# A chunked state update in the delta rule: one compact addition with its blocks copied by two engines, GpSimd's additions divided, and one activation moved

## The chip, the cores and the metric

The kernel runs on one core of a Trainium2 chip. The metric is the device time of one execution in microseconds (us), lower is better. The engines of the core are named as the profile names them: PE (TensorE, matrix products and transposes), DVE (VectorE), ACT (ScalarE), POOL (GpSimd) and SP (SyncE, which only issues DMAs here). They run side by side and meet at semaphores. PSUM is the memory that PE writes, SBUF the one that all engines read. POOL works on SBUF alone.

## The reference

Two layers over x of 8 sequences of 256 tokens of 128 features. Each is a normalisation, an attention and a feed-forward part, with residuals. The change lies in the attention of the first layer, a delta rule with 4 heads of 32 features in chunks of 32 tokens, and in the statistics that a gate reads:

```python
def step(S, inp):
    q_i, k_i, u_i, w_i = inp
    attn_local = jnp.where(incl_lower, q_i @ jnp.swapaxes(k_i, -1, -2), 0.0)
    u_t = u_i - w_i @ S
    o_i = q_i @ S + attn_local @ u_t
    return (S + jnp.swapaxes(k_i, -1, -2) @ u_t, o_i)
S, out = jax.lax.scan(step, S0, xs)          # 256 / 32 = 8 chunks
...
def _stats(x):
    return jnp.stack([x.mean(-1), x.var(-1), jnp.abs(x).mean(-1), jnp.sqrt(jnp.sum(x * x, -1))], -1)
stats = jnp.concatenate([_stats(f_short), _stats(f_long), _stats(delta), _stats(v)], -1)
```

`f_short` and `f_long` are causal filters of v, `delta` is the output of the scan. The statistics and x pass a small network, whose softmax weighs the four streams. After it come an expert feed-forward part (two of eight experts per sequence) and the second layer.

## The kernel before

The kernel is written by hand, engine by engine: each engine has one list of instructions in program order, with its waits. No scheduler moves anything. What comes first on an engine holds up all that stands behind it there.

**The scan.** The eight chunks (n from 0 to 7 in the code, "chunk n" below) run in turn. The state of a head is a 32 x 32 matrix. `Sbd` holds it as a 128 x 128 block diagonal matrix (4 heads) for each of the 8 sequences, in two copies that alternate with n; its zeros are written once by POOL (L1080). For chunk n PE does, in this order:

- w S (L1798), after `state_done` n; DVE then subtracts it from U (L1490, `u_corrected`);
- q S (L1804), after `chunk_out_done` n;
- the increment k^T u into the PSUM tile `psS` (L1811), after `u_corrected`; it is laid out compactly, 128 partitions x 4 x 2 x 32;
- the local part A u (L1823), then `chunk_out_in_ps`;
- a piece of the gate's product with x (L1830), which ACT copies out (L892).

DVE does for chunk n: the correction L1490; an odd job from the table `between` (chunk 1: `gate_logit`, L1431 to L1434; chunk 3: `top_two`, L1438 to L1442); `delta_stats` of the chunk before (L1408, L1409, and L1411 after ACT's square of that chunk, L899); the state update; and the chunk's output (L1507, `chunk_out_done`). The state update is four instructions, one per head, because each head is a block of 32 partitions: L1502 reads the old block of `Sbd` and the increment in PSUM and writes the new block (for chunk 0 a plain copy, L1504).

**ACT** does ahead of the scan's first square two passes over the whole short stream, Square (L881) and Abs (L882), each 128 x 2048. Then, in each chunk, it copies the gate piece (L892) and squares the output (L899). In chunk 1 it does the expert softmax's Exp (L888), with a table load.

**POOL** sums four tensors over 32 features in pairwise additions, `tree_sum`, L1087: widths 16, 8, 4, 2, 1 over 64 rows, five dependent instructions per tree, so 20 in all; the first is 128 x 1024. The trees run beside the scan. Then POOL does a few small steps of the routing (L1105 to L1111).

**After the scan** DVE and ACT finish the statistics, PE transposes them (L1848) and multiplies them with `w1s` (L1879). SP loads `w1s` and a second copy of x after the last chunk's output (L985, L986), each with a semaphore of its own: PE waits for the first, POOL (L1126) for the second.

Of the kernel before, what the change touches and what calls it, by code (L numbers as in the profile page):

```python
# [39 lines left out]
ALU = mybir.AluOpType  # L40
ACT = mybir.ActivationFunctionType
# [41 lines left out]
def attention_mix_kernel(nc, inp, out):  # L83
    ctx = ExitStack()
    with ctx:
# [175 lines left out]
        zeros_done = sem("zeros_done")  # L261
# [31 lines left out]
        w1s_in = sem("w1s_in")  # L293
# [26 lines left out]
        x_again_in = sem("x_again_in")  # L320
# [549 lines left out]

        def heads(ap):
            return ap.rearrange("p g (h d) -> p (g h) d", d=DH)
# [5 lines left out]
        def scalar_gates_and_experts(act):  # L878

            act.wait_ge(short_done, 1)  # L880
            act.activation(square_of[2], SRC[STREAM_ORDER[2]], ACT.Square).then_inc(squares_done, 1)  # L881
            act.activation(short_abs, SRC[STREAM_ORDER[2]], ACT.Abs).then_inc(squares_done, 1)  # L882

            for n in range(NCH):
# [4 lines left out]
                gs = slice(BH * n, BH * n + BH)  # L889
                if n < PIECES_INSIDE:  # L890
# [8 lines left out]
                act.activation(delta_sq[:, gs, :], delta_sl[:, gs, :], ACT.Square).then_inc(squares_done, 1)  # L899
            act.wait_ge(stats_done, 4)  # L900
# [55 lines left out]
        def _(sp):  # L956
# [24 lines left out]
            def load_experts(b):  # L981
                for i in range(TOPK * b, TOPK * b + TOPK):
                    if i == 0:
                        sp.wait_ge(chunk_out_done, NCH)
                        sp.dma_start(w1s, inp["w1s"]).then_inc(w1s_in, 16)  # L985
                        sp.dma_start(xres, inp["x"]).then_inc(x_again_in, 16)  # L986
# [18 lines left out]
        def _(pool):  # L1005
# [74 lines left out]
            pool.memset(Sbd[:], 0.0).then_inc(zeros_done, 1)  # L1080

            def tree_sum(values, sums, column):

                w = DH // 2
                while w:
                    to = sums[:, :, 0:w] if w > 1 else stats[:, :, column:column + 1]
                    pool.tensor_tensor(to, values[:, :, 0:w], values[:, :, w:2 * w], ALU.add).then_inc(trees_done, 1)  # L1087
# [13 lines left out]
            pool.wait_ge(squares_done, 4)  # L1101
# [22 lines left out]
            pool.wait_ge(x_again_in, 16)  # L1124
# [146 lines left out]
        def _(dve):  # L1271
# [132 lines left out]
            def delta_stats(n):  # L1404
# [5 lines left out]
                dve.wait_ge(squares_done, 5 + n + (n == NCH - 1))  # L1410
# [67 lines left out]
            dve.wait_ge(zeros_done, 1)  # L1478
# [7 lines left out]
            for n in range(NCH):  # L1486
# [8 lines left out]
                if n < NCH - 1:  # L1495
                    dve.wait_ge(dS_in_ps, n + 1)
                    for h in range(H):
                        hs = slice(DH * h, DH * h + DH)
                        old, new = (Sbd[hs, i % 2].rearrange("p (bh q) x -> p q bh x", q=Q4)[:, :, :, hs]
                                    for i in (n, n + 1))  # L1500
                        if n:
                            ins = dve.tensor_tensor(new, old, psS[hs], ALU.add)  # L1502
                        else:
                            ins = dve.tensor_copy(new, psS[hs])  # L1504
# [91 lines left out]
        def _(pe):  # L1596
# [196 lines left out]
            for n in range(NCH):  # L1793
                if n:
                    pe.wait_ge(state_done, n)
# [226 lines left out]
```

## Time and profile before

| | |
|---|---|
| time before, median of 3 runs | 444.42 us (443.14 to 444.78) |
| the profiled execution: its own time | 444.17 us |
| its span, first to last instruction | 442.4 us |
| busy share: PE / DVE / ACT / POOL | 84% / 66% / 57% / 42% |
| chain that ended last, by engine | PE 67%, ACT 14%, DVE 9%, POOL 4%, issue 4%, DMA 2% |
| mean granted PE clock | 0.911 of full speed |
| the scan, first increment to the transposes of the statistics | 148.2 to 190.4 us |

The span is the time from the first to the last instruction; the execution's own time is 1.8 us longer. All rows below are of this one execution, in us from the start of the span. Busy shares are means over stages of different kinds; what an edit in one stage is worth is read from that stage's rows: which engine waited last, and for whom. "issue" as a releaser is idle time in which an engine waited for nothing that the profile shows.

### The profile page before, as it was taken

The numbers are of one execution on the slowest core, as the hardware profiler recorded it, in microseconds if no ns is written. First come the engines' busy times: TensorE is split into PE (matmuls) and PEld (weight loads), VectorE is DVE, ScalarE is ACT, GpSimd is POOL, SyncE is SP. The second block draws the span as 40 slices with busy tenths as digits, with TensorE's granted clock in tenths as the row PEclk, the third lists the DMA queues.
The fourth block names the chain that finished last, engine by engine and source line by source line (L and its number), as shares of the span: only waits on it lengthen the run. The fifth ranks groups of instructions, "written<-read, shape, count | busy, mean of one in ns | idle before, by whom it ended". The sixth has DMA issues, their size and how long they took to land.

```text
span 442.4 us, 11724 instructions
## 1 busy us (share of the span) xinstructions
PE 372.2 (84%) x4875; PEld 272.2 (62%) x4875; DVE 290.9 (66%) x513; ACT 250.4 (57%) x401; POOL 184.4 (42%) x209
## 2 busy tenths in 40 slices
PE   0846846768998898978799999977999999999894
PEld 0433545767997776741488887864566666656552
DVE  4795249999948868856476722167877777786311
ACT  1457587868577821246643853410777676676771
POOL 3920081991053795054033897644444524200100
PEclk9978955898999958867889999999899999999999
DMA  7980000003000000080204433222122222220000
GB/s 213 222 157 1 3 3 1 1 7 91 1 1 4 5 4 4 4 309 0 90 7 133 167 114 113 56 56 55 50 56 60 56 67 61 55 61 14 16 13 13
DMA packets 41346, 25.94 MB, mean 59 GB/s; under 512 B 20532, under 2 KB 38477, under 8 KB 41165
## 3 DMA queue, kind: packets, MB, share of 16 engines
q1 hardware_dynamic: 39013, 24.20, 20.4%
q10 hardware_dynamic: 2280, 0.99, 0.9%
q8 instruction: 38, 0.62, 0.6%
q14 instruction: 15, 0.12, 0.1%
HBM read 16.53 MB, written 1.05 MB: 40 GB/s over the span
## 4 chain that ended last, share of the span: by engine, by line
PE 67%; ACT 14%; DVE 9%; POOL 4%; issue 4%; DMA 2%; POOLq 0%; ACTq 0%; DVEq 0%
PE ps L575 7%; PE ps L548 7%; PE ps L1913 6%; PE ps L1896 6%; PE ps L563 5%; PE ps L1742 3%; PE ps L518 2%; POOL arena L1049 2%; PE ps L1628 2%; PE ps L1725 2%; PE ps L535 2%; PE ps L1778 2%; PE ps L1823 1%; PE ps L1909 1%; DVE arena L690 1%
## 5 line engine op out<-in xcount | busy, mean ns | idle before, releaser
L690 DVE TENSOR_REDUCE arena<-ps 128x2 f32<-128x512 f32 x128 | 82.6, 685 | 24.8 <-PE ps L548 24.2
L629 ACT ACTIVATE arena<-ps 128x512 f32<-128x512 f32 x128 | 71.9, 600 | 26.0 <-PE ps L563 21.0
L548 PE MATMUL ps<-arena 96*128 96x256 bf16 x256 | 48.8, 277 | 3.7 <-DVE arena L690 3.6
L563 PE MATMUL ps<-arena 99*128 99x256 bf16 x256 | 48.0, 275 | 1.2 <-DMA arena<-arena 1.0
L575 PE MATMUL ps<-arena 128*9 128x256 f32 x512 | 33.7, 380 | 1.3 <-ACT arena L629 1.0
L548 PEld LDWEIGHTS ps<-arena 96*128 96x128 bf16 x256 | 20.8, 99 | 21.1 <-DVE arena L690 13.2
L563 PEld LDWEIGHTS ps<-arena 99*128 99x128 bf16 x256 | 24.2, 99 | 7.9 <-ACT arena L629 2.5
L1378 DVE TENSOR_TENSOR hT<-arena 128x62 f32<-128x62 f32 (+15 forms) x31 | 27.8, 896 | 1.1
L1118 POOL TENSOR_SCALAR arena<-arena,gall 128x512 f32<-128x512 f32 x10 | 18.5, 1851 | 21.2 <-DMA arena<-in_experts 21.2
L1380 DVE TENSOR_TENSOR arena<-arena,hT 128x62 f32<-128x62 f32 (+15 forms) x31 | 24.2, 781 | 1.1
L735 POOL TENSOR_SCALAR arena<-arena 128x32 bf16<-128x32 f32 x8 | 2.4, 300 | 49.7 <-DVE arena L690 49.7
L1087 POOL TENSOR_TENSOR arena<-arena 128x1024 f32<-128x1024 f32 (+4 forms) x20 | 20.2, 1011 | 3.6 <-ACT arena L1262 2.1
L1896 PE MATMUL ps<-xnT,arena 128*128 128x256 f32 x80 | 21.5, 392 | 0.0
L575 PEld LDWEIGHTS ps<-arena 128*9 128x9 f32 x512 | 10.9, 90 | 15.2 <-ACT arena L629 4.4
L1628 PE MATMUL ps<-ident,arena 128*128 128x128 f32 x64 | 12.9, 386 | 7.6 <-ACT arena L1161 5.4
L927 ACT ACTIVATE arena<-ps,arena 128x256 f32<-128x256 f32 x24 | 10.1, 470 | 15.0 <-PE ps L1896 15.0
L1068 POOL TENSOR_TENSOR y<-y,arena 128x2040 f32<-128x2040 f32 (+1 forms) x2 | 8.7, 4344 | 22.4 <-DVE arena L1380 22.4
L1049 POOL TENSOR_TENSOR arena<-arena,X 128x2040 f32<-128x2040 f32 x1 | 4.5, 4514 | 31.4 <-ACT X L1185 31.4
L1628 PEld LDWEIGHTS ps<-ident,arena 128*128 128x128 f32 x64 | 11.6, 205 | 9.0 <-issue 8.8
L1823 PE MATMUL ps<-arena 32*32 32x32 f32 x512 | 15.0, 210 | 2.2 <-issue 1.9
L1742 PE MATMUL ps<-wm,arena 128*128 128x128 f32 x128 | 15.8, 277 | 1.3 <-ACT arena L1232 1.3
L1742 PEld LDWEIGHTS ps<-wm,arena 128*128 128x128 f32 x128 | 15.3, 192 | 2.1 <-ACT arena L1232 1.7
(331 smaller groups left out, 905.5 us busy)
## 6 DMA issues: line engine op xcount, KB each, us to landing
arena<-arena SPq DMA_DIRECT2D x176, 32.0 KB
arena<-in_experts SPq DMA_DIRECT2D x10, 514.0 KB, 4.6
arena<-in_frev SPq DMA_DIRECT2D x16, 256.0 KB, 5.1
we<-in_experts SPq DMA_DIRECT2D x6, 514.0 KB, 4.6
X<-in_x SPq DMA_DIRECT2D x2, 512.0 KB, 5.2
arena<-arena SPq DMA_DIRECT2D x16, 64.0 KB, 2.0
y<-in_x SPq DMA_DIRECT2D x1, 1024.0 KB, 4.9
out_dram<-k_sl SPq DMA_DIRECT2D x8, 128.0 KB, 1.9
```

The costliest lines, as they stand in the source:

```text
L548: ins = pe.matmul(ps_first[:, u % 2, L * t:L * t + L], KT[0:PAD_ROWS, b % 3, h, P * t:P * t + P], QT[0:PAD_ROWS, b % 3, h, :], start=True, ...
L563: ins = pe.matmul(ps_scores[:, u % 3, L * t:L * t + L], KT[0:PAD_ROWS + MROWS, b % 3, h, P * t:P * t + P], QT[0:PAD_ROWS + MROWS, b % 3, h ...
L575: ins = pe.matmul(ps_out[32 * jj:32 * jj + DS + 1, :], V1[:, b % 5, t, head_of(4 * g + jj), :], E1[:, (4 * g + jj) % 8, t, :], start=(t == ...
L629: act.activation(E1[:, u % 8].rearrange("p t q -> p (t q)"), ps_scores[:, u % 3, :], ACT.Exp, scale=DS ** -0.5).then_inc(l1_exp_done, 1)
L690: dve.reduce_max(row_max[:, b % 2, :, h], ps_first[:, u % 2, :].rearrange("p (t k) -> p t k", t=2), axis=AX.X).then_inc(l1_max_done, 1)
L1087: pool.tensor_tensor(to, values[:, :, 0:w], values[:, :, w:2 * w], ALU.add).then_inc(trees_done, 1)
L1378: link(dve.tensor_tensor(t, bc(A_prob[:, s, :, w:].rearrange("p q c -> p c q"), 3, w), bc(G[:, s, :, 0:w], 1, m), ALU.mult))
L1380: ins = dve.tensor_tensor(G[:, w:, :, 0:w], G[:, w:, :, 0:w], t, ALU.subtract)
L1628: ins = pe.transpose(bank[:, g // 4, P * (g % 4):P * (g % 4) + P], chunk_tile(src, n, bh), ident[:])
L1742: ins = pe.matmul(PB[:, b % 4, D * t:D * t + D], main_h[:, b % 2, k, P * t:P * t + P], main_expert[:, HID + NBLK + P * k:HID + NBLK + P * ...
L1896: ins = pe.matmul(ffn_h[:, u % 2, L * (k % 2):L * (k % 2) + L], expert(b, e)[:, P * k:P * k + P], xnT[:, b, :], start=True, stop=True)
L1913: ins = pe.matmul(yt, hidden_of(b)[:, e, k, P * t:P * t + P], expert(b, e)[:, HID + NBLK + P * k:HID + NBLK + P * k + P], start=False, sto ...
```

## The change

1. **State.** A compact state `state_sums` (128 x 4 x 2 x 32, in memory of `toeplitz` that the long filter has finished with) is kept in SBUF. DVE updates it in one instruction over 128 partitions (L1520; for chunk 0 a copy, L1518), then waits for that itself, and copies heads 0 and 1 into `Sbd`. ACT waits for it too (`state_sums_done`) and copies heads 2 and 3 (`state_scalar_done`). PE's w S now waits for both.
2. **POOL's additions.** The addition of width 16 is done in 4 parts by rows, that of width 8 in 2. The narrower ones stay. 36 instructions in place of 20.
3. **Square and Abs of the short stream.** The Square goes behind ACT's state copies of chunk 0, the Abs behind the square of chunk 0's output. The counts that POOL and DVE wait for on `squares_done` follow.
4. **Semaphores.** The zeroing of `Sbd` counts on `stats_zeroed`, and `w1s` and the second copy of x share `gate_inputs_in`, so that PE and POOL both wait for both loads.

```diff
+        state_sums = toeplitz[:].rearrange("p a h d o -> p (a h d o)")[:, 1024:1280].rearrange("p (q b x) -> p q b x", q=Q4, b=BH)
+        def state_block(n, h):
+            hs = slice(DH * h, DH * h + DH)
+            return Sbd[hs, n % 2].rearrange("p (bh q) x -> p q bh x", q=Q4)[:, :, :, hs], state_sums[hs]
...
             act.wait_ge(short_done, 1)
-            act.activation(square_of[2], SRC[STREAM_ORDER[2]], ACT.Square).then_inc(squares_done, 1)
-            act.activation(short_abs, SRC[STREAM_ORDER[2]], ACT.Abs).then_inc(squares_done, 1)
             for n in range(NCH):
...
                 gs = slice(BH * n, BH * n + BH)
+                if n < NCH - 1:
+                    act.wait_ge(state_sums_done, n + 1)
+                    for h in range(2, H):
+                        block, sums = state_block(n + 1, h)
+                        ins = act.copy(block, sums)
+                    ins.then_inc(state_scalar_done, 1)
+                if n == 0:
+                    act.activation(square_of[2], SRC[STREAM_ORDER[2]], ACT.Square).then_inc(squares_done, 1)
...
                 act.activation(delta_sq[:, gs, :], delta_sl[:, gs, :], ACT.Square).then_inc(squares_done, 1)
+                if n == 0:
+                    act.activation(short_abs, SRC[STREAM_ORDER[2]], ACT.Abs).then_inc(squares_done, 1)
...
-                        sp.dma_start(w1s, inp["w1s"]).then_inc(w1s_in, 16)
-                        sp.dma_start(xres, inp["x"]).then_inc(x_again_in, 16)
+                        sp.dma_start(w1s, inp["w1s"]).then_inc(gate_inputs_in, 16)
+                        sp.dma_start(xres, inp["x"]).then_inc(gate_inputs_in, 16)
...
-                    pool.tensor_tensor(to, values[:, :, 0:w], values[:, :, w:2 * w], ALU.add).then_inc(trees_done, 1)
+                    parts = max(1, w // 4)
+                    for i in range(parts):
+                        rows = slice(NG * H // parts * i, NG * H // parts * (i + 1))
+                        ins = pool.tensor_tensor(to[:, rows], values[:, rows, 0:w], values[:, rows, w:2 * w], ALU.add)
+                    ins.then_inc(trees_done, 1)
...
                     dve.wait_ge(dS_in_ps, n + 1)
-                    for h in range(H):
-                        hs = slice(DH * h, DH * h + DH)
-                        old, new = (Sbd[hs, i % 2].rearrange("p (bh q) x -> p q bh x", q=Q4)[:, :, :, hs]
-                                    for i in (n, n + 1))
-                        if n:
-                            ins = dve.tensor_tensor(new, old, psS[hs], ALU.add)
-                        else:
-                            ins = dve.tensor_copy(new, psS[hs])
+                    if n == 0:
+                        dve.wait_ge(long_in, 16 * 16)
+                        dve.tensor_copy(state_sums, psS).then_inc(state_sums_done, 1)
+                    else:
+                        dve.tensor_tensor(state_sums, state_sums, psS, ALU.add).then_inc(state_sums_done, 1)
+                    dve.wait_ge(state_sums_done, n + 1)
+                    for h in range(2):
+                        block, sums = state_block(n + 1, h)
+                        ins = dve.tensor_copy(block, sums)
                     ins.then_inc(state_done, 1)
...
                     pe.wait_ge(state_done, n)
+                    pe.wait_ge(state_scalar_done, n)
...
-            pe.wait_ge(w1s_in, 16)
+            pe.wait_ge(gate_inputs_in, 32)
```

ACT from the square of the long stream (L1267, after the change L1286) to the first gate piece of chunk 1, before:

```order
L1267 ACTIVATE arena<-arena 128x2048 [waits long_in]
L881 ACTIVATE arena<-arena 128x2048 [waits short_done]
L882 ACTIVATE arena<-arena 128x2048
L892 COPY X<-ps 128x256 [waits gate_x_in_ps]
L899 ACTIVATE arena<-arena 128x256 [waits chunk_out_done]
L888 ACT_TABLE_LOAD
L888 ACTIVATE gw<-gw 8x8 [waits choice_logits_done]
L892 COPY X<-ps 128x256 [waits gate_x_in_ps]
```

The same stretch of ACT after (L902 is the Square, L914 the Abs, L899 the state copies, L912 the square of the chunk's output, L893 the Exp):

```order
L1286 ACTIVATE arena<-arena 128x2048 [waits long_in]
L899 COPY arena<-arena 32x4x2x32 [waits state_sums_done,short_done]
L899 COPY arena<-arena 32x4x2x32
L902 ACTIVATE arena<-arena 128x2048
L905 COPY X<-ps 128x256 [waits gate_x_in_ps]
L912 ACTIVATE arena<-arena 128x256 [waits chunk_out_done]
L914 ACTIVATE arena<-arena 128x2048
L893 ACT_TABLE_LOAD
L893 ACTIVATE gw<-gw 8x8 [waits choice_logits_done]
L899 COPY arena<-arena 32x4x2x32 [waits state_sums_done]
L899 COPY arena<-arena 32x4x2x32
L905 COPY X<-ps 128x256 [waits gate_x_in_ps]
```

The state copies of chunk 1 stand behind the Abs, the table load and the Exp; those of chunk 0 stand ahead of the Square.

DVE in chunk 1, from the subtraction of w S to the chunk's output, before:

```order
L1490 TENSOR_TENSOR arena<-arena,ps 128x256 [waits wS_in_ps]
L1431 SCALAR_TENSOR_TENSOR gw<-ps,bgate 8x8 [waits routing_in_ps]
L1433 TENSOR_REDUCE gw<-gw 8x1 [waits dve_chain]
L1434 TENSOR_TENSOR gw<-gw 8x8 [waits dve_chain]
L1408 TENSOR_REDUCE arena<-arena 128x8 [waits chunk_out_done]
L1409 TENSOR_REDUCE arena<-arena 128x8
L1411 TENSOR_REDUCE arena<-arena 128x8 [waits squares_done]
L1502 TENSOR_TENSOR arena<-arena,ps 32x4x2x32 [waits dS_in_ps]
L1502 TENSOR_TENSOR arena<-arena,ps 32x4x2x32 x3
L1507 TENSOR_TENSOR arena<-ps,small 128x256 [waits chunk_out_in_ps]
```

The same after:

```order
L1509 TENSOR_TENSOR arena<-arena,ps 128x256 [waits wS_in_ps]
L1450 SCALAR_TENSOR_TENSOR gw<-ps,bgate 8x8 [waits routing_in_ps]
L1452 TENSOR_REDUCE gw<-gw 8x1 [waits dve_chain]
L1453 TENSOR_TENSOR gw<-gw 8x8 [waits dve_chain]
L1427 TENSOR_REDUCE arena<-arena 128x8 [waits chunk_out_done]
L1428 TENSOR_REDUCE arena<-arena 128x8
L1430 TENSOR_REDUCE arena<-arena 128x8 [waits squares_done]
L1520 TENSOR_TENSOR arena<-arena,ps 128x256 [waits dS_in_ps]
L1524 COPY arena<-arena 32x4x2x32 [waits state_sums_done]
L1524 COPY arena<-arena 32x4x2x32
L1527 TENSOR_TENSOR arena<-ps,small 128x256 [waits chunk_out_in_ps]
```

Four instructions that read PSUM have become one that does and two that read and write SBUF only.

## Rows read from the trace of the kernel before

**Rows 1.** Chain of waits, in order of time: start, us, what.

```profile
154.71 0.33 ACT arena L899
...
164.85 2.19 DVE gw L1440
```

**Rows 2.** Busy time by chunk, chunks 2 to 6: stretch, us, engines' busy us, PEclk, DMA.

```profile
157.15:163.00 5.85, 5.85 (x162) 4.65 (x162) 3.89 (x10) 0.42 (x1) 5.38 (x7) 0.50 0.01 3
163.00:170.12 7.12, 5.03 (x163) 4.11 (x163) 5.76 (x15) 1.06 (x3) 6.45 (x8) 0.74 0.01 2
170.12:174.97 4.85, 4.85 (x163) 4.00 (x163) 3.98 (x12) 0.42 (x1) 1.86 (x7) 0.65 0.02 3
174.97:179.31 4.34, 3.87 (x164) 3.12 (x163) 3.50 (x10) 0.69 (x2) 0.00 (x0) 1.00 0.04 8
179.31:183.41 4.10, 3.56 (x165) 3.10 (x164) 3.21 (x9) 0.69 (x2) 0.00 (x0) 1.00 0.01 4
```

**Rows 3.** Timeline of PE in the scan: start, us, line, idle before and releaser.

```profile
157.15 1.08 PE L1798 MATMUL ps<-arena 128*32 128x128 f32 x16 [0.46 <-DVE arena L1502]
...
170.12 1.08 PE L1798 MATMUL ps<-arena 128*32 128x128 f32 x16 [2.09 <-DVE arena L1502]
```

**Rows 4.** Timeline of DVE in the scan, same columns.

```profile
155.06 0.42 DVE L1411 TENSOR_REDUCE arena<-arena 128x8 f32<-128x256 f32 x1 [1.08 <-ACT arena L899]
155.40 1.70 DVE L1502 TENSOR_TENSOR arena<-arena,ps 32x256 f32<-32x256 f32 x4
...
164.15 0.42 DVE L1490 TENSOR_TENSOR arena<-arena,ps 128x256 f32<-128x256 f32 x1 [1.77 <-PE ps L1798]
...
164.85 2.17 DVE L1440 TENSOR_TENSOR gw<-gw 8x8 f32<-8x8 f32 x1
...
184.78 0.27 DVE L1419 TENSOR_SCALAR arena<-arena 128x256 f32<-128x256 f32 x1
```

**Rows 5.** Timeline of POOL while DVE did L1440.

```profile
164.64 2.36 POOL L1087 TENSOR_TENSOR arena<-arena 128x1024 f32<-128x1024 f32 x1
```

**Rows 6.** POOL's additions by form, 144 to 175 us: count, busy us, mean ns, idle.

```profile
L1087 POOL TENSOR_TENSOR arena<-arena 128x1024 f32<-128x1024 f32 x4 | 9.5, 2370 | 2.3 <-ACT arena L1262 2.1
L1087 POOL TENSOR_TENSOR arena<-arena 128x256 f32<-128x256 f32 x4 | 2.9, 728 | 0.3
```

**Rows 7.** Timelines of DVE and POOL in an earlier stage, 78 us.

```profile
78.59 4.08 DVE L1378 TENSOR_TENSOR hT<-arena 128x462 f32<-128x462 f32 x1
82.70 4.29 DVE L1380 TENSOR_TENSOR arena<-arena,hT 128x462 f32<-128x462 f32 x1
...
78.18 4.00 POOL L1058 TENSOR_TENSOR arena<-arena,beta_sl 128x2048 f32<-128x2048 f32 x1 [9.61 <-ACT arena L1203]
82.14 4.20 POOL L1058 TENSOR_TENSOR arena<-k_sl,beta_sl 128x2048 f32<-128x2048 f32 x1
```

**Rows 8.** Timelines of DVE and POOL at the start, 9.6 us.

```profile
9.64 0.93 DVE L1304 TENSOR_SCALAR X<-X,small 128x128 f32<-128x128 f32 x3
...
9.59 0.91 POOL L1024 TENSOR_SCALAR X<-X,small 128x128 f32<-128x128 f32 x1
```

**Rows 9.** Timeline of ACT in the scan.

```profile
152.55 1.91 ACT L882 ACTIVATE arena<-arena 128x2048 f32<-128x2048 f32 x1
154.35 0.37 ACT L892 COPY X<-ps 128x256 f32<-128x256 f32 x1
154.60 0.43 ACT L899 ACTIVATE arena<-arena 128x256 f32<-128x256 f32 x1
155.05 1.28 ACT L888 ACT_TABLE_LOAD   x1
156.34 0.21 ACT L888 ACTIVATE gw<-gw 8x8 f32<-8x8 f32 x1
```

**Rows 10.** Timelines of POOL and PE behind the scan.

```profile
193.53 4.51 POOL L1126 TENSOR_TENSOR y<-y,main_y 128x2048 f32<-128x2048 f32 x1 [19.05 <-issue]
...
195.49 1.14 PE L1879 MATMUL ps<-arena 32*128 32x512 f32 x8 [1.39 <-DVE arena L1520]
```

More of the change, by code:

```diff
@@ L260, in attention_mix_kernel @@
         GT_in_ps = sem("GT_in_ps")
-        zeros_done = sem("zeros_done")
+        state_scalar_done = sem("state_scalar_done")
         GT_done = sem("GT_done")
@@ L292, in attention_mix_kernel @@
         gate_x_done = sem("gate_x_done")
-        w1s_in = sem("w1s_in")
+        gate_inputs_in = sem("gate_inputs_in")
         gate_logits_in_ps = sem("gate_logits_in_ps")
@@ L319, in attention_mix_kernel @@
         p_done = sem("p_done")
-        x_again_in = sem("x_again_in")
+        state_sums_done = sem("state_sums_done")
         gate_logits_fm_done = sem("gate_logits_fm_done")
@@ L1079, in _ @@
             pool.wait_ge(uw_in_ps, 2)
-            pool.memset(Sbd[:], 0.0).then_inc(zeros_done, 1)
+            pool.memset(Sbd[:], 0.0).then_inc(stats_zeroed, 1)
             def tree_sum(values, sums, column):
@@ L1100, in _ @@
             tree_sum(heads(square_of[2]), heads(square_of[2]), 4 * STREAM_ORDER[2] + 3)
-            pool.wait_ge(squares_done, 4)
+            pool.wait_ge(squares_done, 5)
             tree_sum(heads(short_abs), heads(short_abs), 4 * STREAM_ORDER[2] + 2)
@@ L1122, in scale_next @@
                     scale_expert(TOPK * (b + 1) + piece // 2)
-            pool.wait_ge(x_again_in, 16)
+            pool.wait_ge(gate_inputs_in, 32)
             pool.wait_ge(main_y_done, NB)
@@ L1409, in delta_stats @@
                 dve.tensor_reduce(stats[:, rows, 10], heads(delta_sl[:, BH * n:BH * n + BH, :]), axis=AX.X, op=ALU.add, apply_absolute_value=True)
-                dve.wait_ge(squares_done, 5 + n + (n == NCH - 1))
+                dve.wait_ge(squares_done, 4 + n + (n > 0) + (n == NCH - 1))
                 ins = dve.reduce_sum(stats[:, rows, 11], heads(delta_sq[:, BH * n:BH * n + BH, :]), axis=AX.X)
@@ L1477, in _ @@
             dve.tensor_copy(w_half(WT_words, 0), PB[:, 0:2, :]).then_inc(WT_done, 1)
-            dve.wait_ge(zeros_done, 1)
+            dve.wait_ge(stats_zeroed, 3)
             dve.wait_ge(norms_done, 2)
```

## The prediction

> **What bounds the kernel now.** I read the chain of waits first: PE holds most of it, so an edit on DVE or ACT counts only where PE stands waiting for it. In the stage of the change the chain runs through ACT into chunk 1's state update, and later through DVE's L1440 [rows 1]. Then the table by chunk. At full granted clock a chunk takes 4.34 and 4.10 us; chunk 2 at half clock (1.2 GHz) takes 5.85 with PE busy throughout; chunk 3 takes 7.12 with PE busy for 5.03 [rows 2]. Last, PE's own timeline: w S of chunk 2 waited 0.46 us for the state update, w S of chunk 4 2.09 us [rows 3]; in chunks 3, 5, 6 and 7 nothing was waited for there. So a shorter update can win at two places, 2.55 us together; everywhere else PE is the bound and the update ends under its work.
>
> **The update.** Before, four instructions, 1.70 us [rows 4]. After, one over 128 partitions with one operand in PSUM: 0.42, as L1490 of that shape [rows 4]. Then about 0.03 for DVE's wait on itself, then two copies within SBUF. The nearest price of a copy is 0.27, a one-source SBUF instruction on 256 elements [rows 4], so 0.54 for two; by the four head blocks of L1502 (1.70 / 4) it would be 0.85. Undisturbed that is 0.42 + 0.03 + 0.54 = 0.99, or 1.30. ACT's half runs beside it: 0.25 from start to start and 0.43 for the second [rows 9], 0.68, with 0.04 for the semaphore, so 0.42 + 0.04 + 0.68 = 1.14 if ACT is free.
>
> POOL is not free, though. L1440, 8 x 8 with both operands in SBUF, took 2.17 us and ended at 167.02, when POOL's 128 x 1024 addition (164.64 to 167.00) ended [rows 4, 5]. In an earlier stage DVE and POOL took strict turns: L1378 waited from 78.59 to POOL's end at 82.18, and the next DVE instruction, ready at 82.70, waited for POOL's next one to 86.34 [rows 7]. Two such instructions in a row cost two waits. No row shows a plain SBUF copy beside POOL. The nearest, three one-source instructions in SBUF beside a POOL instruction, took 0.93 together and ended 0.07 behind it, too soon for the first to have waited [rows 8]; but they carry scalar operands, and the copies do not. Bounds for the copies' waits: nothing, and two whole pieces of 0.73 [rows 6]. I take half a piece for the first and a whole one for the second, since the turns of rows 7 are the only case with an instruction behind another: 0.42 + 0.03 + 0.36 + 0.27 + 0.73 + 0.27 = 2.08 while the trees run, between 0.99 and 2.45. The old adds, one operand in PSUM, never waited (1.70 beside the trees). So up to chunk 3 the new update may well be the longer one.
>
> The Trainium skill, "SBUF — State Buffer", section "Who interferes with whom", speaks against this change: a plain copy within SBUF can enter a mode that takes the port pair which VectorE and GpSimd share, and whoever issues first then holds it for its whole instruction. By that rule the waits apply, and the update is 2.08 or more; by rows 8 alone it would be 0.99.
>
> **Chunk 1 and the moved activations.** The DVE stall of 1.08 us ahead of L1411 [rows 4] goes, because the first output's square no longer stands behind the Abs. But ACT now owes PE half the state. Before, the output's square began to free ACT at 155.04 (154.71 + 0.33) [rows 1]. Without the Abs ahead (1.80 of ACT's time, 154.35 - 152.55) [rows 9] and with the two copies of chunk 0 (0.60 with the overlap) it ends at 153.84. Then follow Abs 1.80, table load 1.28, Exp 0.21 and the two state copies 0.68 [rows 9]: 157.81, plus 0.04 to PE: 157.85. Before, w S began at 157.15 [rows 3]. So chunk 2 starts **0.70 later**: what was a DVE stall comes back as a longer ACT queue. Bounds: 0 (Exp's load overlaps) to 1.0. In chunk 0 ACT's two copies stand behind a long square that stood there before, and DVE does three instructions in place of four; I cost that at nothing, 0.15 at most.
>
> **Chunk 3 and the divided additions.** From chunk 2 to the end of chunk 3's products PE is the bound, so the 0.70 stays: PE would be free for chunk 4 at 170.12 - 2.09 + 0.70 = 168.73. DVE's path: L1490 of chunk 3 ends at 164.57 + 0.70 = 165.27; two tiny instructions take 0.28 (to 164.85); L1440 then waits for a piece, at most 0.73, half 0.36, and ends 0.02 behind it: 165.93. From its end to the update's start there were 170.12 - 0.04 - 1.70 - 167.02 = 1.36: 167.29. The update 2.08, semaphore 0.04: **169.41**, against 170.12 before: **0.71 gained**. With free copies it is 168.73 (PE's end), 1.39 gained; with every wait at its most 170.15, nothing gained. Divided, a tree costs POOL 4 x 0.728 against 2.370 for its first addition, 0.54 more [rows 6], and some 0.2 in the second; four trees end some 3 us later. DVE reads their sums in chunk 7, behind 183.41, and PE the routing steps that follow them in chunk 6, behind 179.31 [rows 2]; nothing waits there. I cost this at nothing, 0.5 if that cover is short.
>
> **Clock.** After the wait of 2.09 PE ran chunk 4 at a mean granted clock of 0.65 and 4.85 us, against 4.34 for the next [rows 2]. The wait becomes 169.41 - 168.73 = 0.68. Between nothing and 0.51 gained; I take **0.25**.
>
> **Behind the scan.** The gate's products now wait for the second copy of x too. It had landed by 193.53, when POOL began with it, and PE needed it at 195.49 [rows 10]: covered by 1.96, and both hang on the same last output, so they move together. Cost nothing; if PE came there over 1.96 sooner after that output, the rest would be a wait. All that follows the scan hangs on it and moves with it.
>
> **Sum.** The 0.70 of chunk 2 is inside the 0.71 gained at chunk 4, so 0.71 + 0.25 = 0.96 less than this execution's 444.17: 443.2. That execution lies 0.25 under the median of 444.42, so 443.2 to 443.5 for a median; I say **443.3**, no change that can be told. A measurement of this kernel tells about 0.5% (2.2 us) from no change, so faster means under 442.2 and slower over 446.6.
>
> **Rivals.**
> (a) The clock holds through chunks 2 and 3. Before, they ran at 0.50 and 0.74 [rows 2]. At 4.34, chunk 3 begins at 157.85 + 4.34 = 162.19, and its DVE path (chunk start to chunk 4: 169.41 - 163.70 = 5.71) gives chunk 4 at 167.90, 2.22 before 170.12, plus 0.51 of clock: 441.4; with free copies another 1.09, 440.4. For it: the same work ran at half clock in chunk 2 and at full clock in chunks 5 and 6 [rows 2], so the clock is near an edge that a shift of timing can tip. Against: before chunk 2 PE had waited 0.46 [rows 3], and that grows to about 1.1. **30%**, middle 440.9.
> (b) Slower: the longer wait ahead of chunk 2 (1.1 in place of 0.46) keeps PE at half clock beyond chunk 4. Then chunks 4 and 5 take 5.85 each in place of 4.85 and 4.34, 2.51 more, and if chunk 6 does too, 1.75 more: 444.17 - 0.71 + 2.51 = 446.0 to 447.7, middle **446.8**. It decides from the point where the granted clock is still low when chunk 4 starts, at 169.4. For: chunk 2 shows that PE can be busy throughout and stay at half clock [rows 2]. Against: it came back in chunk 3 before, under the same work. **13%**.
> (c) The division doesn't do what it says: POOL's four parts run as one block, and DVE's 8 x 8 instruction waits for up to all, 4 x 0.73, half of it 1.46. Then chunk 4 starts 1.10 later than in the forecast, at 170.51: 444.6, and 446.0 with all four. Against: rows 7, where DVE got in after each POOL instruction. **10%**.
>
> **How the numbers follow.** Forecast 47%, (a) 30%, (c) 10%, (b) 13%. Faster: (a) with its lower half and a little of its upper, and a thin tail of the forecast, 0.31. Slower: most of (b), 0.11. Same: 0.58. The range takes in (a) down to 440.3 and (b) up to 446.4, leaving out about a tenth at each end. The forecast's own range is 442.3 (free copies and all of the clock) to 444.2 (every wait at its most, no clock).
>
> **What would show it.** In the new profile: w S of chunk 2 waits for ACT's state copy, later than 157.15 after the same start; the copies on DVE take 0.27 in chunks 5 and 6, and up to 1 us each in chunks 0 to 3, ending with a POOL instruction; the 8 x 8 instruction takes under 0.9; w S of chunk 4 waits under 1.3 us; chunks 5 to 7 are no shorter. If chunks 5 and 6, at full clock, are shorter, the claim that PE is the bound there is wrong. If the granted clock of chunks 2 and 3 is up, (a) holds.

## The result: 0.8% slower, by the state that reaches PE later in chunks 0 and 1

| | before | after |
|---|---|---|
| median of 20 and 20 runs | 442.21 us (438.27 to 448.07) | 444.70 us (442.03 to 449.72) |
| after / before | | 1.008, 95% interval 1.0055 to 1.0105 |
| a second and a third comparison, 12 runs of the change each | 443.30, 442.55 | 445.08, 446.72; 1.0091 (1.0054 to 1.0128), 1.0079 (1.0037 to 1.0120) |

The forecast was 443.3 and no change to be told; the measured time lies inside the range, its sign is the other one. The ratios leave out executions more than 1.5% above the fastest of the same kernel, so they are not quite the quotients of the medians, which stand 0.4 to 0.9% apart.

The rows below are of the second profiled execution of the changed kernel (span 441.5 us; in the first one, of 449.72 us, the scan began 2.8 us later, behind a stretch that the change does not touch). Its page reads much as before: PE 84% busy, the chain 67% PE, 15% ACT, 8% DVE. First its table by chunk, chunks 0 to 6 with the columns of [rows 2]:

```profile
149.34:153.06 3.72, 3.36 (x132) 2.55 (x133) 3.44 (x6) 3.66 (x5) 3.55 (x6) 0.85 0.02 4
153.06:159.66 6.60, 4.77 (x166) 3.84 (x166) 3.91 (x11) 6.51 (x9) 6.21 (x11) 0.76 0.02 5
159.66:166.06 6.40, 6.13 (x163) 4.89 (x163) 3.28 (x8) 1.47 (x4) 5.96 (x10) 0.50 0.02 5
166.06:171.55 5.49, 4.77 (x164) 3.85 (x163) 4.13 (x14) 1.97 (x5) 5.15 (x9) 0.73 0.01 3
171.55:175.32 3.77, 3.68 (x162) 2.96 (x162) 3.31 (x11) 1.22 (x3) 3.15 (x8) 1.00 0.02 4
175.32:180.33 5.01, 4.05 (x163) 3.23 (x162) 2.72 (x8) 1.59 (x4) 0.86 (x4) 1.00 0.02 7
180.33:184.39 4.06, 3.61 (x164) 3.15 (x163) 2.52 (x8) 1.59 (x4) 0.00 (x0) 1.00 0.01 4
```

Times of each chunk, from the start of w S to the next (chunk 0 from its first increment, chunk 7 to the gate's first product), of all profiled executions of the two kernels:

| | 0 | 1 | 2 | 3 | 4 | 5 | 6 | 7 | scan |
|---|---|---|---|---|---|---|---|---|---|
| before | 3.32 | 5.64 | 5.85 | 7.12 | 4.85 | 4.34 | 4.10 | 12.08 | 47.30 |
| before, again | 3.32 | 5.64 | 4.56 | 5.16 | 5.85 | 5.85 | 4.29 | 11.28 | 45.96 |
| after | 3.70 | 6.67 | 6.40 | 5.46 | 3.78 | 6.19 | 4.09 | 11.00 | 47.28 |
| after, again | 3.72 | 6.60 | 6.40 | 5.49 | 3.78 | 5.01 | 4.06 | 11.86 | 46.91 |
| after, third | 3.65 | 6.66 | 6.68 | 5.85 | 4.53 | 4.98 | 4.45 | 11.84 | 48.64 |

What repeats is at the front: chunks 0 and 1 take 10.31 to 10.37 us in place of 8.96 both times, 1.4 us more, and chunk 2 runs at a granted clock of 0.50 (1.2 GHz) in all three. From chunk 2 to the gate the executions of one kernel lie 1.3 and 1.7 us apart (38.34 and 37.00 before, 36.91, 36.59 and 38.33 after), so one trace says little there.

PE's timeline of the same execution, columns as in [rows 3]; the first two lines answer to it, the last to [rows 10]:

```profile
159.66 1.08 PE L1819 MATMUL ps<-arena 128*32 128x128 f32 x16 [1.56 <-ACT arena L899]
...
171.55 0.64 PE L1819 MATMUL ps<-arena 128*32 128x128 f32 x16 [0.72 <-DVE arena L1524]
...
178.97 0.80 PE L1844 MATMUL ps<-arena 32*32 32x32 f32 x30 [0.87 <-issue]
...
191.19 3.67 PE L1869 MATMUL ps<-ident,arena 128*128 128x128 f32 x16 [2.52 <-ACT arena L916]
196.25 1.24 PE L1900 MATMUL ps<-arena 32*128 32x512 f32 x4 [1.39 <-DVE arena L1540]
```

PE now waits 1.56 us ahead of chunk 2, and for ScalarE's copies (L899), where it had waited 0.46 for VectorE. Ahead of chunk 4 it waits 0.72 in place of 2.09. ACT's timeline shows what stood in front of those copies, and answers to [rows 9]:

```profile
150.09 1.92 ACT L1286 ACTIVATE arena<-arena 128x2048 f32<-128x2048 f32 x1
152.03 0.81 ACT L899 COPY arena<-arena 32x256 f32<-32x256 f32 x2
152.87 1.91 ACT L902 ACTIVATE arena<-arena 128x2048 f32<-128x2048 f32 x1
...
154.94 0.42 ACT L912 ACTIVATE arena<-arena 128x256 f32<-128x256 f32 x1
155.26 1.90 ACT L914 ACTIVATE arena<-arena 128x2048 f32<-128x2048 f32 x1
157.17 1.28 ACT L893 ACT_TABLE_LOAD   x1
158.47 0.21 ACT L893 ACTIVATE gw<-gw 8x8 f32<-8x8 f32 x1
158.70 0.81 ACT L899 COPY arena<-arena 32x256 f32<-32x256 f32 x2
```

ScalarE is busy without a gap from 150.09 to 159.51: the long square, the copies of chunk 0, the short square, a gate copy, chunk 0's square, the absolute values (L914), the table load, Exp, and only then chunk 1's copies. The sums that these copy were ready at 156.40.

DVE's timeline, answering to [rows 4]: L1524 are its two copies in chunks 0, 1, 2, 3 and 4, L1459 the 8 x 8 instruction, L1430 the reduction that had waited 1.08:

```profile
151.35 1.08 DVE L1524 COPY arena<-arena 32x256 f32<-32x256 f32 x2
...
155.68 0.40 DVE L1430 TENSOR_REDUCE arena<-arena 128x8 f32<-128x256 f32 x1
...
156.43 1.40 DVE L1524 COPY arena<-arena 32x256 f32<-32x256 f32 x2
...
162.90 1.05 DVE L1524 COPY arena<-arena 32x256 f32<-32x256 f32 x2
...
167.91 0.60 DVE L1459 TENSOR_TENSOR gw<-gw 8x8 f32<-8x8 f32 x1
...
170.28 1.21 DVE L1524 COPY arena<-arena 32x256 f32<-32x256 f32 x2
...
174.25 0.58 DVE L1524 COPY arena<-arena 32x256 f32<-32x256 f32 x2
```

And POOL's additions by form, 144 to 176 us, answering to [rows 6]:

```profile
L1105 POOL TENSOR_TENSOR arena<-arena 128x256 f32<-128x256 f32 x28 | 20.0, 739 | 2.9 <-ACT arena L1281 2.1
```

Beside the additions a pair of copies takes 1.05 to 1.40 us, and 0.58 when GpSimd is done with them.

### The profile page after: what moved, and what is told of

The parts are those of the page before. It is cut to its first block, busy times and chain, and to the rows that moved or that the text cites. A ratio compares the mean times of both kernels' runs of the same rounds, so it can differ in the third digit from the quotient of the medians.

```text
span 447.8 us, 11756 instructions
## 1 busy us (share of the span) xinstructions
PE 375.3 (84%) x4875; PEld 273.5 (61%) x4875; DVE 289.6 (65%) x506; ACT 256.8 (57%) x415; POOL 186.8 (42%) x225
## 3 DMA queue, kind: packets, MB, share of 16 engines
HBM read 16.53 MB, written 1.05 MB: 39 GB/s over the span
## 4 chain that ended last, share of the span: by engine, by line
PE 67%; ACT 15%; DVE 8%; issue 4%; POOL 4%; DMA 2%; POOLq 0%; ACTq 0%; DVEq 0%
PE ps L575 7%; PE ps L548 7%; PE ps L1934 6%; PE ps L1917 6%; PE ps L563 5%; PE ps L1762 3%; PE ps L518 2%; PE ps L535 2%; POOL arena L1064 2%; PE ps L1745 2%; PE ps L1798 2%; PE ps L1900 2%; PE ps L1844 1%; PE ps L1719 1%; PE ps L1729 1%
## 5 line engine op out<-in xcount | busy, mean ns | idle before, releaser
L1105 POOL TENSOR_TENSOR arena<-arena 128x256 f32<-128x256 f32 (+2 forms) x36 | 22.9, 653 | 3.6 <-ACT arena L1281 2.1
L1917 PE MATMUL ps<-xnT,arena 128*128 128x256 f32 x80 | 20.6, 379 | 0.0
L1648 PE MATMUL ps<-ident,arena 128*128 128x128 f32 x64 | 12.1, 368 | 7.7 <-ACT arena L1180 5.4
```

The costliest lines, as they stand in the source:

```text
L1105: ins = pool.tensor_tensor(to[:, rows], values[:, rows, 0:w], values[:, rows, w:2 * w], ALU.add)
L1648: ins = pe.transpose(bank[:, g // 4, P * (g % 4):P * (g % 4) + P], chunk_tile(src, n, bh), ident[:])
L1917: ins = pe.matmul(ffn_h[:, u % 2, L * (k % 2):L * (k % 2) + L], expert(b, e)[:, P * k:P * k + P], xnT[:, b, :], start=True, stop=True)
```

## Experiments

All run the full computation. Medians and the ratio to the kernel before in the same group of runs:

| kernel | runs | median us | before | ratio (95%) |
|---|---|---|---|---|
| pool_only | 12 | 442.50 | 443.01 | 0.9949 (0.9908 to 0.9990) |
| abs_only | 12 | 440.94 | 443.01 | 0.9978 (0.9930 to 1.0026) |
| pool_abs, again | 12, 12 | 440.35, 442.09 | 443.01, 442.02 | 0.9947 (0.9911 to 0.9983), 0.9984 (0.9941 to 1.0027) |
| before_again | 12 | 443.65 | 443.30 | 0.9999 (0.9946 to 1.0052) |
| pool_whole | 12 | 445.01 | 443.30 | 1.0066 (1.0024 to 1.0109) |
| copies_dve | 6 | 447.31 | 443.30 | 1.0153 (1.0087 to 1.0219) |
| copies_act | 12 | 444.38 | 442.55 | 1.0062 (1.0015 to 1.0109) |
| exp_late, again | 12, 12 | 444.27, 443.91 | 442.02, 443.28 | 1.0071 (1.0033 to 1.0108), 1.0015 (0.9974 to 1.0057) |
| abs_late | 12 | 442.00 | 443.28 | 0.9980 (0.9940 to 1.0019) |
| queue_fixed, again, third | 12, 12, 12 | 441.63, 443.47, 441.90 | 443.01, 442.02, 442.55 | 0.9935 (0.9893 to 0.9977), 1.0053 (1.0019 to 1.0086), 0.9985 (0.9944 to 1.0026) |
| reordered | 12 | 443.78 | 442.02 | 1.0005 (0.9960 to 1.0051) |
| delayed | 12 | 448.82 | 442.55 | 1.0095 (1.0035 to 1.0155) |

The theory tested is that the loss is the lateness of the state in chunks 0 and 1, by ScalarE's queue, with what the clock makes of it. Its rivals are the compact update itself (VectorE's turns with GpSimd), and the divided additions.

**One part alone.** pool_only divides GpSimd's additions in the kernel before; abs_only moves the absolute values; pool_abs does both and keeps the old state update.

```diff
-                    pool.tensor_tensor(to, values[:, :, 0:w], values[:, :, w:2 * w], ALU.add).then_inc(trees_done, 1)
+                    for i in range(parts):
...
+                        ins = pool.tensor_tensor(to[:, rows], values[:, rows, 0:w], values[:, rows, w:2 * w], ALU.add)
```

> Kernel before with GpSimd's tree additions of width 16 and 8 divided, and nothing else. Theory A (the change loses where PE waits for ACT's state copies in chunk 1 and wins where the 8 x 8 instruction of chunk 3 no longer waits for a whole addition): the 8 x 8 instruction takes under 0.9 us in place of 2.17, w S of chunk 4 waits about 1.4 us less, time 1 to 1.5 us under before. Theory B (the compact state itself costs, by its copies' turns with GpSimd): the same here, since the copies are not in it. Theory C (the time is lost outside the scan, where seven more waits on PE move the borders of its instruction loads): no change, within 0.1%.

> Kernel before with only the Abs of the short stream moved behind the square of chunk 0's output; the Square stays ahead of it. Theory A: DVE's stall of 1.08 us ahead of the first output's sum goes and nothing on ACT is waited for by PE, so w S of chunk 2 waits 0 to 0.1 in place of 0.46; time 0 to 0.5 us under before. Theory B: the same. Theory C: no change.

> Kernel before with the divided additions and the moved Abs, the state update as it was (four DVE instructions that read PSUM). Theory A: both gains add up, 1.5 to 2 us under before, so 4 to 5 us under the changed kernel. Theory B: the same, since the update is what costs. Theory C: no change against before.

None of the three is slower than the kernel before; pool_abs measured 0.5 and 0.2% under it, and the second interval does not exclude that nothing is gained. The loss is therefore in the compact update, or in what it asks of ScalarE.

**The order on ScalarE.** queue_fixed is the change with Exp and its table load put behind chunk 1's state copies and the absolute values behind chunk 1's square; run three times.

```diff
-                if n == 1:
-                    act.wait_ge(choice_logits_done, 1)
-                    act.activation(choice[:, 0:8], choice[:, 0:8], ACT.Exp).then_inc(choice_exp_done, 1)
...
                     ins.then_inc(state_scalar_done, 1)
+                if n == 1:
+                    act.wait_ge(choice_logits_done, 1)
+                    act.activation(choice[:, 0:8], choice[:, 0:8], ACT.Exp).then_inc(choice_exp_done, 1)
...
-                if n == 0:
+                if n == 1:
                     act.activation(short_abs, SRC[STREAM_ORDER[2]], ACT.Abs).then_inc(squares_done, 1)
```

> The changed kernel with two edits on ACT: in chunk 1 the Exp with its table load stands behind the state copies, and the Abs behind chunk 1's square in place of chunk 0's. Theory A: w S of chunk 2 no longer waits for ACT (1.15 us in the changed kernel); 1 to 1.5 us under the changed kernel, about level with before or a little over. Theory B: at most 0.5 us under the changed kernel. Theory C: level with the changed kernel, since it has the same waits on PE.

> The same kernel as queue_fixed, again, beside the others of this group: theory A wants it 0.3 to 0.8% under the kernel before, as first measured (0.9935); if that first ratio was luck of its runs, 0 to 0.3%.

> The same kernel as queue_fixed, a third time. Theory A: chunks 0 and 1 together 8.4 us, and the median 2 to 4 us under after_third; between 0.5% under and 0.5% over the kernel before. Rival B (the compact update itself costs): within 1.5 us of after_third.

The first trace by chunk, chunks 0 to 2 (PE's busy time, granted clock, DMA share, GB/s), and then its ACT timeline in chunk 1:

```profile
147.87:151.52 3.65, 3.02 (x133) 1.00 0.02 4
151.52:156.25 4.73, 3.84 (x163) 1.00 0.03 7
156.25:161.00 4.75, 4.03 (x164) 0.96 0.03 7
```

```profile
154.70 0.81 ACT L895 COPY arena<-arena 32x256 f32<-32x256 f32 x2 [0.81 <-DVE arena L1520]
155.53 1.28 ACT L900 ACT_TABLE_LOAD   x1
...
157.51 1.89 ACT L914 ACTIVATE arena<-arena 128x2048 f32<-128x2048 f32 x1
```

The copies run as soon as the sums are there (ACT had been idle for 0.81), and w S of chunk 2 follows without a wait. Chunk 1 takes 4.73, and 4.81 and 5.18 in the other two traces, in place of 6.6. Chunk 2 ran at 0.96 here, but at 0.53 in the other two. The median of the 36 executions is 442.36 against 445.22 of the change's 44: the loss is gone. It is the medians that show this; the scan took 44.54, 46.21 and 47.30 us in the three traces, against 46.91 to 48.64 in the change. queue_fixed keeps the change's extra waits on PE, its shared semaphore of the two loads, the compact update and the divided additions, so none of these is the loss. Whether anything is won over the kernel before is not settled: the three ratios lie on both sides of 1 and further apart than their intervals allow.

**One of the two moves.** exp_late moves the Exp alone, abs_late the absolute values alone; each diff is its half of the one above.

> The change, with chunk 1's Exp (and the table load that goes with it, 1.28 us) put behind ScalarE's two state copies of that chunk; the absolute values stay behind chunk 0's square. Theory A (ScalarE's queue in chunk 1 makes w S of chunk 2 wait 1.15 to 1.70 us, and the low granted clock of chunk 2 hangs on that wait): the copies come 1.5 us earlier, so w S of chunk 2 waits at most 0.3 us, chunk 1 takes 4.7 to 5.2 us in place of 6.6, chunk 2 4.6 to 5.9 in place of 6.4, and the median is 1 to 3 us under the change's. Rival B (the loss is the compact update itself, wherever ScalarE's queue stands): chunk 1 loses 1 us less, but the median stays within 1 us of the change's. Rival C (the absolute values behind chunk 0's square are the larger part): w S of chunk 2 still waits over 0.5 us, and the median lies no more than 1 us under the change's.

> The same kernel as exp_late. Theory A in its strict form (the state comes 0.9 us later in chunk 1 than with both moves, though w S of chunk 2 waits only 0.25 us): 0.4 to 0.9% over the kernel before again, chunks 0 and 1 together 8.9 us. If the first ratio was the luck of its runs: within 0.3% of the kernel before, level with abs_late.

> The change, with the absolute values alone moved from behind chunk 0's square to behind chunk 1's; the Exp and its table load stay ahead of chunk 1's state copies. By the other traces ScalarE then ends chunk 0's square about 1.9 us after w S of chunk 1 starts, load and Exp take 1.5, so the two copies begin at about 3.5 us behind that start, against 3.2 with both moves and 4.1 with the Exp alone. Theory A (the time at which the state comes in chunk 1 decides): chunk 1 takes 5.0 to 5.6 us, w S of chunk 2 waits under 0.4 us for the copies, and the median is within 0.5% of the kernel before, 1.5 to 3.5 us under the change's. Rival B (each move gives back a little): 0.3 to 0.7% over the kernel before.

ScalarE's copies of chunk 1 begin 5.6 to 5.7 us behind the start of w S in the change, 4.1 and 4.2 in exp_late, 3.9 in abs_late, 3.2 in queue_fixed. The ratios are 1.008 to 1.009, 1.007 and 1.002, 0.998, and 0.999 as the mean of three. Moving the absolute values alone gives back all, by 12 executions (the scan of its one trace, 46.96 us, is no shorter than the change's); moving the Exp alone gives back between 0.1 and 0.7%, and its two ratios do not agree well. The first trace of exp_late, chunks 1 to 4, and PE ahead of its chunk 2:

```profile
153.99:159.01 5.02, 3.93 (x162) 1.00 0.03 7
159.01:165.69 6.68, 6.00 (x163) 0.52 0.02 5
165.69:171.54 5.85, 5.85 (x163) 0.50 0.02 3
171.54:177.40 5.86, 5.86 (x164) 0.50 0.01 3
```

```profile
159.01 0.94 PE L1819 MATMUL ps<-arena 128*32 128x128 f32 x16 [0.25 <-ACT arena L895]
```

This was a miss of the theory in its first form. The wait ahead of chunk 2 is down to 0.25 and chunk 1 to 5.02, yet PE runs chunks 2, 3 and 4 at half clock. In exp_again there was no wait there at all, and chunks 2 and 3 ran at 0.52 and 0.50. So the long wait is not needed for the low clock; that part of the theory had to be dropped.

**The lateness by itself.** delayed is the kernel before, with head blocks of its old update done twice, one in chunk 0 and two in chunk 1.

```diff
+                        for again in range({(0, 0): 2, (1, 0): 2, (1, 1): 2}.get((n, h), 1)):
+                            if again:
+                                link(ins)
                             if n:
                                 ins = dve.tensor_tensor(new, old, psS[hs], ALU.add)
```

> The kernel before, with one head block of the state update done twice in chunk 0 and two of them in chunk 1 (each 0.42 us, reading PSUM), so that the state comes some 0.45 us later in chunk 0 and 0.9 us later in chunk 1, as it does in the change; nothing else differs. Theory A (the lateness in chunks 0 and 1 is the change's loss, with what the clock makes of it): chunk 0 about 3.75 us, chunk 1 about 6.5, chunks 0 and 1 together 10.2 to 10.4 us against 8.96 before, chunk 2 at a clock near 0.5, and the median 1.3 to 3.5 us over the kernel before. Rival B (the loss lies in the compact update itself, in every chunk): the two chunks lengthen as above, but the median is within 1.3 us of the kernel before. Rival D (PE has slack behind chunk 2, at the 1.3 to 2.1 us wait ahead of chunk 4, which the delay only moves): the median is level within 0.5 us.

> The change again, on the chip of the other three, so that they have a yardstick beside the kernel before: 0.6 to 1.1% over the kernel before, as twice measured; chunks 0 and 1 together 10.2 to 10.5 us.

Its chunks 0 to 2, and VectorE and PE there:

```profile
152.33:156.10 3.77, 3.42 (x133) 0.86 0.01 4
156.10:163.86 7.76, 4.79 (x164) 0.72 0.02 6
163.86:169.71 5.85, 5.85 (x162) 0.50 0.01 3
```

```profile
153.88 2.17 DVE L1507 COPY arena<-ps 32x256 f32<-32x256 f32 x5
...
157.95 2.35 DVE L1434 TENSOR_TENSOR gw<-gw 8x8 f32<-8x8 f32 x1
...
161.22 2.59 DVE L1505 TENSOR_TENSOR arena<-arena,ps 32x256 f32<-32x256 f32 x6
```

```profile
163.86 1.06 PE L1801 MATMUL ps<-arena 128*32 128x128 f32 x13 [2.58 <-DVE arena L1505]
```

Chunk 0 is 0.45 longer, as meant. Chunk 1 is 2.1 longer, not 0.9: moved in time, the 8 x 8 instruction (L1434) now met one of GpSimd's whole additions, 2.35 us in place of 0.40. Chunk 2 ran at 0.50, and the kernel is 0.95% slower (by the medians 6.3 us, past the 1.3 to 3.5 expected) without any state copy within SBUF, any divided addition or any state work on ScalarE. Lateness at this place is enough for a loss of the change's size. The delay was larger than the change's, so it does not give a price per microsecond.

**The compact update.** copies_dve puts all four copies on VectorE, pool_whole undoes the division in the change, copies_act is queue_fixed with all four copies on ScalarE.

```diff
-                    for h in range(2):
+                    for h in range(H):
                         block, sums = state_block(n + 1, h)
                         ins = dve.tensor_copy(block, sums)
```

> The changed kernel with all four state copies on DVE and none on ACT, so that PE waits for DVE alone. Theory A (ACT's queue in chunk 1 is what costs): w S of chunk 2 no longer waits for ACT, 1 to 2 us under the changed kernel although the four copies take 2 to 2.8 us beside GpSimd. Theory B (the copies' turns with GpSimd cost): no better or worse than the changed kernel, as each update then has four turns in place of two.

> The changed kernel with GpSimd's additions whole again (20 in place of 36). Theory A and B alike: the SBUF copies on DVE take turns with additions of up to 2.37 us, so a pair takes up to 3 us or more in chunks 0 to 3 (1.0 to 1.4 divided), and PE waits for DVE there; 1 to 3 us over the changed kernel. Theory C (time lost outside the scan): level with the changed kernel.

> queue_fixed, with all four copies of the state on ScalarE and none on VectorE. ScalarE's pair took 0.81 us, so four take some 1.3, and the update 0.42 + 0.04 + 1.3 = 1.8 us, with no turns beside GpSimd. Theory A (what matters is when the state comes in chunks 0 and 1): chunk 0 and chunk 1 each 0.3 to 0.6 us longer than in queue_fixed, later chunks much the same; the median 0.5 to 2 us over queue_third. Rival E (the turns of VectorE's copies with GpSimd, 0.7 us a copy, are the loss, also through the additions of GpSimd that they hold up): the median 1 us or more under queue_third.

VectorE's copies in chunk 3 of copies_dve and PE behind them, VectorE's copies in chunk 1 of pool_whole, and PE ahead of chunk 4 in copies_act:

```profile
171.05 2.73 DVE L1518 COPY arena<-arena 32x256 f32<-32x256 f32 x4
```

```profile
173.83 1.08 PE L1812 MATMUL ps<-arena 128*32 128x128 f32 x16 [2.26 <-DVE arena L1518]
```

```profile
154.17 2.49 DVE L1520 COPY arena<-arena 32x256 f32<-32x256 f32 x2
```

```profile
170.21 1.08 PE L1813 MATMUL ps<-arena 128*32 128x128 f32 x16 [1.57 <-ACT arena L895]
```

copies_dve, expected 1 to 2 us under the change, is 2 us over it: four copies in turn with GpSimd take 2.73, and w S waits 1.32, 0.43, 0.20 and 2.26 us ahead of chunks 1 to 4. So turns do cost where VectorE's share ends last. pool_whole was expected 1 to 3 us over the change and is level with it: its pair takes 2.49 beside whole additions, but ScalarE's copies ended still later (w S of chunk 2 waited 1.70 for them). Ahead of chunk 2 of the change, then, the turns are covered by ScalarE's queue. copies_act has no turns and still loses 0.6%, 2.5 us over queue_third: four copies on ScalarE in a row take 1.65, w S waits 0.34 to 1.57 for them ahead of chunks 1 to 4, and chunks 0 and 1 take 9.91. So a loss comes without the turns, and queue_fixed has the turns without the loss, by the medians above.

**More work moved off ScalarE's front, and repeats.** reordered also puts the long stream's square behind chunk 0's copies, the short stream's behind chunk 1's, and the absolute values behind chunk 2's square.

```diff
-            act.activation(square_of[1], SRC[STREAM_ORDER[1]], ACT.Square).then_inc(squares_done, 1)
...
                     ins.then_inc(state_scalar_done, 1)
+                if n == 0:
+                    act.activation(square_of[1], SRC[STREAM_ORDER[1]], ACT.Square).then_inc(squares_done, 1)
```

> The change, with all of ScalarE's long work put behind state copies: the long stream's square goes from the code ahead of the scan to behind chunk 0's copies, Exp with its table load behind those of chunk 1, the absolute values behind chunk 2's square. Theory A: in no chunk does ScalarE's half of the state come late, so chunk 0 takes 3.3 to 3.5 us in place of 3.7, chunks 1 and 2 take 4.5 to 5.0 each, the scan to the gate's first product 43.5 to 44.8 us, and the median is 2.5 to 4 us under the change's (0.4 to 0.9% under the kernel before). Rival B (VectorE's copies, which take turns with GpSimd's pieces, hold the update at 1.0 to 1.4 us whatever ScalarE does): no gain beyond moving the Exp alone, median within 0.7 us of that. Rival C (the late absolute values and square delay GpSimd's additions into chunks 3 to 6, where the copies then wait for pieces): chunks 4 to 6 grow by 0.5 us each and the median is level with the kernel before.

> The same kernel as pool_abs (the old state update, divided additions, moved absolute values), again: 0.3 to 0.7% under the kernel before, as first measured (0.9947), and level with queue_again if the compact update is worth nothing once ScalarE's queue is put right; if the compact update is worth its shorter chunk 4, queue_again is 1 us or more faster than this.

> The kernel before once more, for a second trace of its scan. From the first increment to the gate's first product it took 47.3 us in the first trace. Theory A (the first trace of before was of the usual kind): 46.5 to 48. Theory D (the first trace of before was an unlucky one, with the half clock over chunks 2, 3 and 4 and the 8 x 8 instruction at the very start of a long addition): 44 to 46, so that the gains I counted in chunks 3 and 4 were mostly not there to be had. Time within 0.3% of before.

> The changed kernel once more, beside before on the same chip. If the change itself costs: 0.4 to 1% over before, and the scan 46.5 to 48 us again, with PE waiting 1 us or more for ACT's state copies ahead of chunk 2. If the 0.8% was chance: within 0.3% of before.

reordered missed what was expected of it: chunk 0 takes 3.19, the shortest of all, but chunk 1 takes 6.00, of which PE stood 1.48 for "issue", and the time is level with the kernel before. What was won in chunk 0 did not shorten the whole here; one kernel does not show why. The lowest median is that of pool_abs, with the old update: 440.76 for 24 executions, 443.05 for 171 of the kernel before. Its first ratio shows a gain, the second does not exclude that there is none.

## Why the prediction went wrong, step by step

**What bounds the kernel.** Right in kind: PE is the bound, and the update counts where PE waits, ahead of chunks 2 and 4. The 2.55 us on offer were one execution's. In the second trace of the kernel before, its chunks 2 to 4 and VectorE in chunk 3 were:

```profile
158.11:162.67 4.56, 4.56 (x163) 0.73 0.01 4
162.67:167.83 5.16, 3.79 (x164) 0.96 0.02 3
167.83:173.68 5.85, 5.85 (x162) 0.50 0.03 6
```

```profile
164.08 0.65 DVE L1440 TENSOR_TENSOR gw<-gw 8x8 f32<-8x8 f32 x1
...
166.07 1.70 DVE L1502 TENSOR_TENSOR arena<-arena,ps 32x256 f32<-32x256 f32 x4
```

The 8 x 8 instruction took 0.65, not the 2.17 of [rows 4], and the waits were 0.32 and 1.28, 1.60 together.

**The update.** The copies take turns with GpSimd, as forecast. From the addition's start to the second copy's end it took 1.53, 1.84, 1.51 and 1.64 us in chunks 0 to 3, against a forecast of 2.08 between 0.99 and 2.45, and 1.02 without GpSimd, against 0.99. The old update's 1.70 is no worse than that. By the Trainium skill, "SBUF — State Buffer", section "Who interferes with whom", when a VectorE instruction uses the port pair that it shares with GpSimd, as a copy within SBUF can, whichever of the two issues first holds the pair for its whole instruction; the trace agrees, with second copies of 0.72 to 0.79 beside pieces of 0.72 to 0.79 and 0.28 alone, and of 1.32 and 1.33 beside the undivided additions of 1.25 in pool_whole. Rows 8 were no measure for a copy.

**Chunks 0 and 1: the step that failed.** "In chunk 0 ... I cost that at nothing, 0.15 at most" and "chunk 2 starts 0.70 later". Measured from the first increment, chunk 2 starts at 10.32 in place of 8.96: 1.36 later, outside the stated bounds of 0 to 1.0. The mechanism was named; its size was wrong. ScalarE's two copies of chunk 0 stand behind the long square, which ended after VectorE's sums, so PE got the state 0.4 later already there. (In the trace shown PE's clock fell in chunk 0 too, to a mean of 0.85, and PE was itself busy until then; in the third trace it was 1.00, and w S of chunk 1 waited 0.28 for the copies. Chunks 0 and 1 together take 10.32 and 10.31, so the sum does not hang on that clock.) For chunk 2 the sum goes along ScalarE's queue. Chunk 0's square ended at 6.02 where 5.65 was forecast, since the copies of chunk 0 took 0.84 of the queue, and another 0.12 because the two squares beside them no longer overlapped, not 0.60 (0.37). From there to the end of chunk 1's copies it was 4.15 where 3.97 was forecast, most of it the pair's 0.81 for 0.68 (0.18). The signal to PE took 0.15, not 0.04 (0.11). Together 0.66, and with the forecast 0.70 the 1.36. Abs, table load and Exp took what was forecast.

**Chunk 3.** "Chunk 4 starts at 169.41", 21.22 us behind the first increment; it started at 22.21. Of this 0.66 is the late chunk 2, and 0.33 chunks 2 and 3, where PE also stood 0.27 for "issue". Against the execution that the sum was made from, at 21.93, that is 0.28 later; against the other, at 18.69, it is 3.5. So the 0.71 was the second term that failed: a gain over a bad stretch of one trace. The division did what it says: the 8 x 8 instruction took 0.60, w S of chunk 4 waited 0.72.

**Clock.** The 0.25 for chunk 4 was too small: it takes 3.78 in two traces of three in place of 4.85 and 5.85. But chunk 5 gives part of that back: the two together take 8.8 to 10.0, against 9.2 and 11.7. And chunk 2 was at half clock for 6.4 us and more, which the forecast took at 5.85. Rival (b) had the longer wait ahead of chunk 2 right but its place wrong: it laid the price on chunks 4 and 5, which ran at 0.74 to 1.00; rival (a) fell with chunk 2's 0.50, rival (c) with the 0.60. In five traces with over 1 us of wait ahead of chunk 2 (the change three times, pool_whole, delayed) its clock was 0.50; in those with less it lay between 0.50 and 1.00. That is a leaning, not a cause shown: exp_late had half clock without the wait.

How much of the loss is clock can only be estimated. Over all executions with a granted clock on record, the kernel before has a mean of 443.44 us at a mean granted clock of 0.9155 (171), the change 445.62 at 0.9103 (44). Among those of the kernel before 0.01 of clock goes with 2.8 us. So some 1.5 of the 2.2 us would go with the clock and 0.7 with waits. What tips the clock stays open.

**Behind the scan, and chunks 5 to 7.** Both held in the main. PE waited 1.39 for the gate's first operands, as in [rows 10]. Chunks 5 and 6 take 9.07 to 10.28 together, against 8.44 and 10.14, and chunk 7 11.0 to 11.9 against 12.1 and 11.3. The reason is not PE's work alone, though: see the last section. At the end the transposes waited 2.52 for ScalarE's Sqrt (L916), so a clock gain in chunk 7 is capped.

## What to carry to other kernels

When a second engine takes over half of a value that the bound waits for, walk that engine's whole queue up to it: activations that nobody waited for become part of the path, and two moves in the order cost or save more here than the copies themselves. A wait that one trace shows is a sample: take a second execution before a gain is counted against it. Where lateness stands at the front of a stage that PE bounds, price what the clock may make of it too, at either level.

## What the runs showed that was not expected

PE at full clock stops in A u of chunk 5, 0.87 us in the rows above for "issue", 1.42 in queue_fixed and 1.38 in pool_abs, each time behind a 16 KB transfer of the instruction queue (one of 38 in the execution, 0.62 MB). The kernel before stopped for 0.36 at that place and for 1.06 in A u of chunk 1, where the change stopped for 0.27. How long a stop is does not follow from when PE gets there: chunk 5 began 26.0 us behind the first increment in two traces of the change, with stops of 1.42 and 0.87, and at 23.08 in pool_abs_again, where PE did not stop in it. That these stops are the loading of instructions was only read from the trace, and not tried.

The 8 x 8 instruction shows how much the phase between VectorE and GpSimd decides: 0.40 in chunk 1 of the kernel before, 2.35 in delayed; 2.17 in chunk 3 of one execution, 0.65 in another.
